# Hidden FFN values: one fp32 product and an fp32 turn in place of two fp16 products, with block sizes two words apart

## What was changed

The product with the block size is made once, by GpSimd in fp32, with the fp32 size; `ffn_s_hi`, `ident16` and the two fp16 views are gone. TensorE turns the fp32 values (`flip_row`), ScalarE casts them, TensorE subtracts the cast (`take_hi`), and ScalarE casts the rest, as for the softmax values. On TensorE the subtraction stands after the energies of the second tile (first tile) and after the value product (second tile). The users of `turn` wait for the second cast. The block sizes `pair_s` and `ffn_s` lie two words apart. `down_s` is made by a product with a scalar operand.

```diff
--- before.py
+++ after.py
@@ -79,7 +79,6 @@
         ident = sb("ident", [P, P])
         ones = sb("ones", [P, P])
         neg_ident = sb("neg_ident", [P, P], F16)
-        ident16 = sb("ident16", [P, P], F16)
         half_pow = sb("half_pow", [P, 2])
         img = sb("img", [P, CH, ROWS, D])
         vsum = sb("vsum", [P, CH, 2, D])
@@ -110,14 +109,12 @@
         pair_x = sb("pair_x", [P, 2 * D])
         pair_v = sb("pair_v", [P, 2 * D])
         pair_r = sb("pair_r", [P, 3, 2 * D], BF16)
-        pair_s = sb("pair_s", [P, 4, PBLK])
+        pair_s = sb("pair_s", [P, 4, PBLK, 2])[:, :, :, 0]
         xqT = sb("xqT", [P, PAIRS, 2, 2, KT, P], F16)
         gated = sb("gated", [P, 2, INNER])
         ffn_v = sb("ffn_v", [P, 2, INNER])
-        hq = ffn_v[:, :, :].bitcast(F16).rearrange("p t (q n) -> p t q n", q=2)
         ffn_r = sb("ffn_r", [P, 3, INNER], BF16)
-        ffn_s = sb("ffn_s", [P, 2, 5, FBLK])
-        ffn_s_hi = sb("ffn_s_hi", [P, 2, FBLK], BF16)
+        ffn_s = sb("ffn_s", [P, 2, 5, FBLK, 2])[:, :, :, :, 0]
         row_s = sb("row_s", [P, 2, 2])
         down_s = sb("down_s", [P, 2])
         hqT = sb("hqT", [P, 2, KC, P], F16)
@@ -145,7 +142,6 @@
         turn = ps("turn", [P, 2, 512])
         rows = ps("rows", [P, 2, 512])
         energy_flat = energy[:, :, :].rearrange("p a b -> p (a b)")[:, 0:S]
-        turn16 = turn[:, :, :].bitcast(F16)[:, :, 0:KC * P]
         turn_flat = turn[:, :, :].rearrange("p a b -> p (a b)")[:, 0:S]
 
 
@@ -218,7 +214,9 @@
         ffn_rounded = sem("ffn_rounded")
         ffn_quantised = sem("ffn_quantised")
         hq_turned = sem("hq_turned")
-        hq_taken = sem("hq_taken")
+        hq_hi = sem("hq_hi")
+        hq_rest = sem("hq_rest")
+        hq_lo = sem("hq_lo")
         down_ready = sem("down_ready")
         down_taken = sem("down_taken")
         pool_step = sem("pool_step")
@@ -340,7 +338,6 @@
             nc.gpsimd.memset(ones[:], 1.0)
             pool.wait_ge(pool_step, 2)
             nc.gpsimd.tensor_scalar(neg_ident[:], ident[:], -1.0, 0.0, ALU.mult, ALU.add).then_inc(consts_ready, 1)
-            nc.gpsimd.tensor_scalar(ident16[:], ident[:], 1.0, 0.0, ALU.mult, ALU.add).then_inc(consts_ready, 1)
 
             def times_blocks(o, a, s):
 
@@ -365,8 +362,7 @@
 
             def ffn_value_of(f, t):
                 pool.wait_ge(ffn_rounded, 2 * f + t + 1)
-                times_blocks(hq[:, t, 0], ffn_r[:, 2], ffn_s_hi[:, t]).then_inc(ffn_quantised, 1)
-                times_blocks(hq[:, t, 1], ffn_r[:, 2], ffn_s[:, t, 4]).then_inc(ffn_quantised, 1)
+                times_blocks(ffn_v[:, t], ffn_r[:, 2], ffn_s[:, t, 4]).then_inc(ffn_quantised, 1)
 
             def slot(J, b, j, par):
                 if there(J, -4):
@@ -478,6 +474,11 @@
                         .then_inc(squared, 1)
 
                 hq_out = hqT[:, :].rearrange("p q k t -> p q (k t)")
+
+                def hidden_copies(t):
+                    turned_copy(hq_out[:, 0], turn_flat, hq_turned, 2 * (J - 4) + t + 1, hq_hi)
+                    turned_copy(hq_out[:, 1], turn_flat, hq_rest, 2 * (J - 4) + t + 1, hq_lo)
+
                 prep, dp = PREP[j], 1 - par
                 tok = slice(prep * 2 * P, (prep + 1) * 2 * P)
                 if there(J, 0):
@@ -485,7 +486,7 @@
                 elif there(J, -3):
                     silu(0, 0)
                 if there(J, -4):
-                    turned_copy(hq_out, turn16, hq_turned, 2 * (J - 4) + 1, hq_taken)
+                    hidden_copies(0)
                 if there(J, -2):
                     turned_copy(xqT[:, (j - 2) % PAIRS, 0].rearrange("p a k t -> p (a k t)"), turn[:, 0, :],
                                 xq_turned, J - 2 + 1, xq_hi)
@@ -505,7 +506,7 @@
                 if there(J, -3) and there(J, 0):
                     silu(0, 0)
                 if there(J, -4):
-                    turned_copy(hq_out, turn16, hq_turned, 2 * (J - 4) + 2, hq_taken)
+                    hidden_copies(1)
                 if there(J, 3):
                     turned_copy(yT[:, dp, 0, :, tok], rows[:, 1, :].rearrange("p (k t) -> p k t", k=KT),
                                 y_ready, J + 3 + 1, y_hi)
@@ -580,7 +581,7 @@
             def weight(what, n):
                 if what == "attention":
 
-                    pe.wait_ge(consts_ready, 2)
+                    pe.wait_ge(consts_ready, 1)
                     pe.wait_ge(attn_w_loaded, 64)
                     for n in range(TURN_A):
                         if n > 1:
@@ -643,7 +644,7 @@
                     if t:
                         pe.wait_ge(prob_lo, 2 * J + 1)
                     elif there(J, -4):
-                        pe.wait_ge(hq_taken, 2 * (J - 4) + 2)
+                        pe.wait_ge(hq_lo, 2 * (J - 4) + 2)
                     flip_row(prob[:, t], range(0, S, P)).then_inc(prob_turned, 1)
 
                 def rest_prob(t):
@@ -672,16 +673,15 @@
                     last.then_inc(gate_up_ready, 1)
 
                 def turn_hq(f, t):
-                    for q in range(2):
-                        pe.wait_ge(ffn_quantised, 4 * f + 2 * t + q + 1)
-                        for c, at in enumerate(CHUNKS):
-                            last = nc.tensor.matmul(turn16[:, q, c * P:(c + 1) * P], hq[:, t, q, at:at + P],
-                                                    ident16[:], start=c == 0, stop=True, is_transpose=True,
-                                                    skip_group_check=True)
-                    last.then_inc(hq_turned, 1)
+                    pe.wait_ge(ffn_quantised, 2 * f + t + 1)
+                    flip_row(ffn_v[:, t], CHUNKS).then_inc(hq_turned, 1)
+
+                def rest_hq(f, t):
+                    pe.wait_ge(hq_hi, 2 * f + t + 1)
+                    take_hi(hqT[:, 0].rearrange("p k t -> p (k t)")).then_inc(hq_rest, 1)
 
                 def down(f, t, bank):
-                    pe.wait_ge(hq_taken, 2 * f + t + 1)
+                    pe.wait_ge(hq_lo, 2 * f + t + 1)
                     for c in range(KC):
                         last = mm3(rows[:, bank, 0:D], [hqT[:, q, c, :] for q in range(2)],
                                    [dT[:, q, c, :] for q in range(2)], c == 0, c == KC - 1)
@@ -702,13 +702,15 @@
                     if there(J, -1):
                         pe.wait_ge(prob_lo, 2 * (J - 1) + 2)
                     else:
-                        pe.wait_ge(hq_taken, 2 * (J - 5) + 2)
+                        pe.wait_ge(hq_lo, 2 * (J - 5) + 2)
                     turn_hq(J - 4, 0)
                 if there(J, 0):
                     energies(1)
+                if there(J, -4):
+                    rest_hq(J - 4, 0)
                 if there(J, -2) or there(J, 3):
                     if there(J, -4):
-                        pe.wait_ge(hq_taken, 2 * (J - 4) + 1)
+                        pe.wait_ge(hq_lo, 2 * (J - 4) + 1)
                     elif there(J, -1):
                         pe.wait_ge(prob_lo, 2 * (J - 1) + 2)
                 if isinstance(J, int) and J in ROUND_IN:
@@ -756,6 +758,9 @@
                                        [xnT[:, dp, q, k, prep * D:(prep + 1) * D] for q in range(2)],
                                        k == 0, k == KT - 1)
                     last.then_inc(y_ready, 1)
+                if there(J, -4):
+                    rest_hq(J - 4, 1)
+                if there(J, 3):
                     if there(J, -4):
                         pe.wait_ge(down_taken, 2 * (J - 4) + 1)
                     elif there(J, -1):
@@ -882,7 +887,7 @@
                          vdiff[:, :, :, 0:1], vdiff[:, :, :, D + 1:PADW]):
                 nc.vector.memset(edge, 0.0).then_inc(zeros_ready, 1)
             dve.wait_ge(zeros_ready, 6)
-            dve.wait_ge(consts_ready, 2)
+            dve.wait_ge(consts_ready, 1)
 
             def weight(what, n):
                 if what == "attention":
@@ -999,12 +1004,10 @@
                     largest = tick(nc.vector.tensor_reduce(row_s[:, t, 0:1], s[:, 1], AX.X, ALU.max))
                     settle(largest)
                     inverse = tick(nc.vector.reciprocal(row_s[:, t, 1:2], row_s[:, t, 0:1]))
-                    tick(nc.vector.tensor_tensor(down_s[:, t:t + 1], row_s[:, t, 0:1], w_size[:, 4, 0:1], ALU.mult))
+                    tick(nc.vector.tensor_scalar(down_s[:, t:t + 1], row_s[:, t, 0:1], w_size[:, 4, 0:1], None,
+                                                 ALU.mult))
                     settle(inverse)
-                    high = tick(nc.vector.tensor_scalar(ffn_s_hi[:, t], s[:, 1], row_s[:, t, 1:2], None, ALU.mult))
-                    settle(high)
-                    tick(nc.vector.scalar_tensor_tensor(s[:, 4], s[:, 1], row_s[:, t, 1:2], ffn_s_hi[:, t],
-                                                        ALU.mult, ALU.subtract))
+                    tick(nc.vector.tensor_scalar(s[:, 4], s[:, 1], row_s[:, t, 1:2], None, ALU.mult))
 
                 def finish(f, t, bank):
 
@@ -1047,7 +1050,7 @@
 
```

(6 more changed lines are left out.)

## What the kernel has to compute

```python
def fp4_quant_dequant(x):
    xb = x.reshape(shape[:-1] + (shape[-1] // BLOCK, BLOCK))        # BLOCK = 16
    scale = jnp.max(jnp.abs(xb), axis=-1, keepdims=True) / 6.0
    scale = jnp.maximum(scale, jnp.float32(1e-12))
    xn = xb / scale
    idx = jnp.searchsorted(_MID, jnp.abs(xn))
    return (_GRID[idx] * jnp.sign(xn) * scale).reshape(shape)

h = jnp.concatenate([_L0_tok_ref(x), txt], axis=1)                  # [16, 768, 256]
h = h + attention(_layernorm(h))                                    # softmax over 768 tokens
x = _layernorm(h)
g = silu(fp4_linear(x, w_gate)) * fp4_linear(x, w_up)               # [.., 704]
h = h + fp4_linear(g, w_down)                                       # g is rounded in blocks too
```

## Where the time went without the edit

| | before |
|---|---|
| median of three runs | 1860.52 us |
| profiled execution, span | 1867.3 us |
| TensorE matmul busy (PE) | 1416.8 us, 76% |
| VectorE busy (DVE) | 1631.2 us, 87% |
| ScalarE busy (ACT) | 847.1 us, 45% |
| GpSimd busy (POOL) | 885.5 us, 47% |
| VectorE from 600 to 1300 us | 659.82 of 700 us |
| TensorE from 600 to 1300 us | 567.68 of 700 us |
| GpSimd product to fp16 with the bf16 size, L348 | 96 times 1374 ns |
| GpSimd product to fp16 with the remainder, L348 | 96 times 1388 ns |
| GpSimd product to fp32 (division by sizes), L348 | 96 times 1387 ns |
| VectorE first size product of hidden blocks, L834 | 96 times 391 ns |
| the same for the layer inputs, L834 | 48 times 181 ns |
| chain that ended last | DVE 48%, issue 25%, PE 16% |

### One profiled run, no edit

One profiled execution on the slowest core, in us unless ns is written; L12 is line 12 of the kernel. 1 busy time (PEld: TensorE's weight loads), 2 busy tenths in 40 slices (PEclk: granted clock), 3 DMA queues, 4 the chain that ended last, 5 costly groups with the idle time before them and its releaser, 6 DMA issues.

```text
span 1867.3 us, 30718 instructions
## 1 busy us (share of the span) xinstructions
PE 1416.8 (76%) x10450; PEld 1023.6 (55%) x10450; DVE 1631.2 (87%) x3871; ACT 847.1 (45%) x1095; POOL 885.5 (47%) x608
## 2 busy tenths in 40 slices
PE   1236577788778788878778787878778887889975
PEld 1114355556556566556556565556556655667653
DVE  0675779999999999999999999899999999998876
ACT  0214254545536364545536354545536454555421
POOL 1443534554545554454544555455554545454433
PEclk6557789989999999989989999989999899999998
DMA  2010010101001010101001010101001010000000
GB/s 83 34 51 25 6 38 14 38 20 37 21 19 46 12 43 21 37 22 36 22 19 46 12 42 22 37 21 36 24 18 47 12 40 24 12 12 13 6 12 17
DMA packets 33093, 51.35 MB, mean 28 GB/s; under 512 B 1670, under 2 KB 16294, under 8 KB 32934
## 3 DMA queue, kind: packets, MB, share of 16 engines
q1 hardware_dynamic: 32934, 49.26, 7.9%
HBM read 36.67 MB, written 12.58 MB: 26 GB/s over the span
## 4 chain that ended last, share of the span: by engine, by line
DVE 48%; issue 25%; PE 16%; ACT 4%; POOL 4%; DMA 2%; DVEq 1%; SPq 0%; POOLq 0%; ACTq 0%
DVE ffn_s_hi L1004 8%; PE gu L542 6%; PE energy L542 5%; DVE gated L979 4%; DVE ffn_s L828 4%; PE rows L542 4%; DVE prob L966 2%; DMA img<-in_x_dram 2%; DVE stats L1120 2%; DVE xn L1030 2%; DVE yT L865 2%; POOL rstd L386 2%; DVE stats L1069 1%; DVE ffn_r L856 1%; DVE ffn_r L843 1%
## 5 line engine op out<-in xcount | busy, mean ns | idle before, releaser
L542 PE MATMUL gu<-gT,xqT 128*128 128x352 f16 x1152 | 229.6, 341 | 218.7 <-DVE gated L979 218.1
L471 ACT ACTIVATE gated<-gu,w_size 128x352 f32<-128x352 f32 x192 | 106.3, 554 | 526.8 <-PE gu L542 522.7
L348 POOL TENSOR_TENSOR ffn_v<-ffn_r,ffn_s_hi 128x704 f16<-128x704 bf16 x96 | 131.9, 1374 | 363.2 <-DVE ffn_r L860 363.2
L542 PEld LDWEIGHTS gu<-gT,xqT 128*128 128x128 f16 x1152 | 110.3, 103 | 293.9 <-DVE gated L979 236.4
L542 PE MATMUL energy<-xnT,yT 128*128 128x512 f16 (+1 forms) x1152 | 233.1, 358 | 14.6 <-issue 7.3
L542 PE MATMUL gu<-uT,xqT 128*128 128x352 f16 x1152 | 241.8, 354 | 0.0
L542 PE MATMUL rows<-vo,probT 128*128 128x256 f16 x1728 | 217.5, 283 | 9.3 <-DVE vo L865 9.3
L542 PE MATMUL rows<-dT,hqT 128*128 128x256 f16 x1728 | 208.1, 276 | 17.1 <-DVE yT L865 12.3
L542 PEld LDWEIGHTS rows<-vo,probT 128*128 128x128 f16 x1728 | 176.4, 102 | 43.9 <-DVE vo L865 10.7
L542 PEld LDWEIGHTS rows<-dT,hqT 128*128 128x128 f16 x1728 | 168.8, 99 | 47.7 <-DVE yT L865 19.2
L458 ACT CAST probT<-turn 128x768 f16<-128x768 f32 x192 | 152.9, 796 | 81.9 <-PE turn L552 75.7
(11 more groups left out here) (138 smaller groups left out, 2996.5 us busy)
## 6 DMA issues: line engine op xcount, KB each, us to landing
img<-in_x_dram SPq DMA_DIRECT2D x16, 768.0 KB
out_dram<-res SPq DMA_DIRECT2D x48, 256.0 KB, 2.1
img<-in_x_dram SPq DMA_DIRECT2D x32, 381.0 KB
h<-in_txt_dram SPq DMA_DIRECT2D x32, 256.0 KB, 2.7
w_in<-in_L_ffn_w_gate_dram SPq DMA_DIRECT2D x1, 704.0 KB
w_in<-in_L_ffn_w_up_dram SPq DMA_DIRECT2D x1, 704.0 KB
w_in<-in_L_ffn_w_down_dram SPq DMA_DIRECT2D x1, 704.0 KB
w_in<-in_L_attn_Wq_dram SPq DMA_DIRECT2D x1, 256.0 KB, 2.8
```

The lines of the kernel that those rows point to most:

```text
L348: return nc.gpsimd.tensor_tensor(o.rearrange("p (n k) -> p n k", k=BLK), a.rearrange("p (n k) -> p n k", k=BLK), s.unsqueeze(2).broadcast_ ...
L471: nc.scalar.activation(gated[:, t, a * HALF:(a + 1) * HALF], gu[:, 0, 0:HALF], ACT.Silu, scale=w_size[:, 2, 0:1]).then_inc(silu_ready, 1)
L542: return nc.tensor.matmul(o, l, r, start=first, stop=last)
```

## Forecast, written ahead of the run

VectorE, busy 87% of the span, was taken to bound the kernel. From 1860 us, 170 us off for VectorE and 35 us added for the TensorE and ScalarE exchange gave 1725 us, range 1675 to 1785 us.

## On the chip

Faster: a run takes 3.9% less time than it did.

The changed kernel took 1790.28 us (median of four runs, 1786.24 to 1793.13) against 1861.11 us for the kernel before. The ratio is 0.9607 with a 95% interval of 0.9588 to 0.9626: 71 us faster, where 136 us were forecast, and just above the range. The profiled execution took 1793.13 us with a span of 1791.3 us.

What follows compares the result with a forecast made beforehand.

Steps and rivals of the forecast that it cites:

- 170 us off VectorE: VectorE's block-size instructions: about 255 us of its time go, less a third, leaving a gain of about 170 us.
- rounding product: VectorE's 44-value product for the upper half of the block sizes: held by GpSimd, 1.66 against 0.23 us, 137 us in all.
- one-value product: VectorE product just before the 44-value one: 885 ns on average, about 0.15 us free, another 71 us held.
- a third: Deduction from 255 us of VectorE time: the 16-bit instruction on packed values meets the tail of long GpSimd additions; leaves 170 us.
- a stride of two words keeps a product free: VectorE's fp32 block-size product replacing the rounding one: with values two words apart, GpSimd was expected not to hold it.
- The term for the exchange: Two subtracting TensorE matmuls, two ScalarE casts for one copy, and bank waits per tile: up to 140 us, mostly hidden, counted 35.
- TensorE's clock did rise: On TensorE: fewer long waits should keep its clock up; no size given.
- The strongest way to the other side: Strided VectorE products held as before, bank waits not hidden, exchange costing 50 us: about 1890 us; slower given 0.04.
- One reading was too wide: In the steady part, most waits of ScalarE, GpSimd and TensorE were said to end on VectorE, about 94% busy there.

## Afterwards

### Why the prediction was half right: the hold was passed on

**The direction was right.** VectorE bounds this kernel, much of its busy time was time held by GpSimd, and the change takes some of it away. The kernel is 71 us faster (ratio 0.9607, 0.9588 to 0.9626), of 136 us forecast.

**The step that failed: 170 us off VectorE.** The prediction found 255 us of VectorE time on four instructions of the block sizes: 137 us on the product that writes their bf16 part (the rounding product), which it expected to become free once its fp32 successor has a stride of two words; 71 us on the one-value product before it; and the remaining 47 us on the subtraction behind it and the first scale product, for which the rows say 60 us (40.2 us, and 391 - 181 ns 96 times). It took off a third, 85 us, because the 16-bit instruction that takes the upper halves of the values to be rounded would meet the tail of the long GpSimd operations, and booked 170 us. VectorE's busy time fell by 94.3 us:

| busy time of VectorE | forecast, us | measured, us |
|---|---|---|
| rounding product, replaced by the fp32 product | -137 | -79.4 |
| one-value product | -71 | -66.2 |
| subtraction (gone) and first scale product | -47 | -59.6 |
| upper-half instruction and the one behind it | +85 | +123.6 |
| variance sum of the second normalisation | 0 | -17.5 |
| all other rows | 0 | +4.8 |
| sum | -170 | -94.3 |

So the mechanism was right and two terms had the wrong size. The new product is held as the old one was, by the short GpSimd product beside it: 79.8 us in place of the 22 us that it would take free, 58 us short. And 124 us came back on the next instructions, 39 us more than a third of 255 us: the upper-half instruction rose from 49.7 to 160.1 us, the one behind it from 33.0 to 46.2 us. The main cause of the shortfall is one for both: VectorE is still held there by the same GpSimd operations. A hold belongs to the GpSimd instruction that causes it, and the next VectorE instruction of a kind that can be held inherits it.

Three runs show it. With three long GpSimd operations of the image part (sum of squares, vertical difference, horizontal gradient) cut to 4 values, the upper-half instruction of the changed kernel fell from 1668 to 672 ns and the kernel by 85 us, to 1705.07 us; the same cut in the kernel before took the rounding product from 1658 to 405 ns and the kernel by 142 us, to 1722.69 us. So the same operations held one instruction before and another after. (That the two shortened kernels are only 17.6 us apart is another matter: VectorE's busy time differs by 76.3 us there, and 62.1 us of that turn into idle time.) And with the one-value product alone rewritten in the kernel before, its row lost 66 us while the subtraction two instructions later gained 114 us (40.2 to 153.9 us); the kernel won 24 to 26 us.

What the move does bring is that VectorE gets other work done before it is caught. In the slots with image work it starts its 1.75 us image sum first, and there GpSimd waits in its turn: its vertical difference went from 3.52 to 4.84 us on average. In the first tile the stretch from the row maximum to the exponents fell by 2.1 us an image, out of the 9.3 us that went between the row maximum and the gate product behind the block sizes.

The Trainium skill, on the page SBUF — State Buffer, section SBUF: two separate sides, says that GpSimd and VectorE share a port pair under an exclusive lock, that a VectorE instruction takes part with a two-port mode or with two SBUF inputs, and that the loser "fully blocks". The traces agree, in both directions: the 44-value product was held for 1.24 us to the end of GpSimd's product, and GpSimd's difference lasted 5.04 us beside VectorE's sum from two SBUF tensors.

**The assumption behind the first of the two terms failed: that a stride of two words keeps a product free.** The strided product still took 831 ns on average and 1.24 us beside a GpSimd product. With the sizes packed again the changed kernel took 1789.23 us against 1790.28 us, and the product 804 ns. The other strided products were short only because no GpSimd instruction ran beside them any more: with a second GpSimd product put back, the first scale product took 545 ns in place of 188 ns, with its stride. The Trainium skill, on the page VectorE: DVE Perf Modes, section What auto-detection actually checks, asks for step one only of the 16-bit modes, and for the two-port mode of one source only that both sides lie in SBUF and that their outermost dimensions of more than one element are even or equal. By that rule a stride cannot free a 44-value product, and the run with the packed sizes agrees.

**The term for the exchange was about right.** Two subtracting matmuls, a second cast and the wait for the bank were booked at 35 us. With the subtraction and the second cast left out the changed kernel took 1747.86 us, 42 us less (45 us by the ratios). It is all idle time of VectorE, 254.4 against 210.8 us, with the same busy time. So the exchange makes 7 to 10 us of the 65 us that are missing. The rest is the VectorE term: net of the exchange the change gained 71 + 42 = 113 us and not 170 us (119 us by the spans of the two profiled executions). That is more than the 94.3 us of busy time, because VectorE's idle time without the exchange is also 25 us less than in the kernel before (210.8 against 236.1 us), which the prediction did not book.

**What the 113 us are made of.** The GpSimd product that is gone was named but not priced by itself. With a second product put back the changed kernel took 1845.13 us, 52 to 55 us slower, mostly by 42 us more of VectorE's busy time: the first scale product was held again (188 to 545 ns). TensorE waited 64.5 us in place of 12.0 us for the hidden values, but VectorE's idle time grew by only 7 us. The one-value product is worth 24 to 26 us by itself in the kernel before. The rest, 32 to 37 us, was not taken apart further; such parts do not simply add, since each changes what the next one meets.

**TensorE's clock did rise**, as was said. The mean granted clock went from 0.895 to 0.929 of full speed, and TensorE's busy time fell by 24 us although it has two more matmuls per tile, 47.5 us of them. In the middle slot of an image TensorE is idle for 3.7 us in both kernels, and the six gate matmuls behind that take 1.94 us in place of the 1.06 us of others, with a granted clock of 0.50: half speed, the 1.2 GHz level. In the last slot the idle time before the gate matmuls that follow VectorE's image sum fell from 4.03 to 1.04 us, the six matmuls behind it from 1.94 to 1.07 us, and the granted clock there rose from 0.50 to 1.00. What the clock is worth of the 71 us no run shows.

**The strongest way to the other side** that was named, the new product held just as before and the exchange visible, happened in both of its halves: all 96 instances of the product meet GpSimd (1.24 us on average in an image pair's first tile, 0.42 us in its second), and the exchange costs 42 us. Its 1890 us do not follow from its own terms, since with the 40.2 us of the removed subtraction and 50 us for the exchange 1860 us become 1870 us. The time still fell, because that case left three gains out: the GpSimd product that is gone, the one-value product, and the work that VectorE now does before it is held.

**One reading was too wide.** Most of ScalarE's waits in the steady part were said to end on VectorE. From 600 to 1300 us 235 us of them end on TensorE's gate and up matmuls, 55 us on VectorE. The sum does not use it.

### What to carry to other kernels

A hold of one engine by another has to be followed past the instruction on which the profile shows it: look for the next instruction of the same kind in the order, and book only the work that fits in between. Such time is taken away for good by what runs less on the other engine, as the removed GpSimd product did here. Placing work that cannot be held beside the long GpSimd operations should do the same; that was not tried beyond what the move brought by itself. Much is left to take: the exponent instruction of the layer inputs takes 1908 ns on average in both kernels and 0.29 us where GpSimd is idle, an estimated 78 us of hold (1618 ns 48 times) that the change did not touch. A layout that is meant to avoid a hold should be judged on an instance that still meets the other engine, not on a mean that fell.

### What the runs showed of the hardware

- A VectorE product with one SBUF source was held by a GpSimd instruction with its 44 values packed (804 ns on average) and two words apart (831 ns). The instruction on 704 16-bit values that reads every second half-word was held too: 3.25 us beside the tail of a GpSimd operation, 0.51 us free.
- The product of one value with a scalar operand was not held: 0.19 us at 983.50 us, with a GpSimd product under way since 983.40 us. The same product as one of two tensors was held, 1.31 us.
- The hold works the other way too. The GpSimd operations beside VectorE's two long image sums rose from 3.52 to 4.84 us and from 2.85 to 4.15 us on average; the sums take 1.75 us each in most slots. A GpSimd difference of 4 values took 1.60 us on average beside the first of these sums and 0.30 us without it.
- Which of two instructions goes first cannot be read from recorded starts this close: the rounding product (1040.08 us) was held to the end of the difference on GpSimd that started 0.02 us later (1040.10 us), and the image sum (1000.67 us) ran through while the difference that started 0.01 us earlier (1000.66 us) was the one that got longer.
- Where GpSimd had two operations back to back, its second one started while the first held VectorE instruction was ending: in the kernel before with the one-value product rewritten the long operation began at 984.75 us, and the subtraction that came at 984.87 us was held for 3.36 us.
